# A two-layer graph network on 50,000 nodes: a bulk copy in smaller pieces with another queue order, an edge network at other steps, a longer ring for reloaded rows

## The diff under test

A unit of the copy has five rows per partition in place of six (78 units, not 65), and there are four buffers, not three. SyncE issues the store of unit u ahead of the load of unit u+3, where before the load of unit u+2 came ahead of the store of unit u. The units are dealt out as (1, 1, 0, 1) per quad in stage A, all on VectorE, and two per quad in stage B, one of four of them on VectorE. The pieces of the edge network are issued at other places of the quads' steps on TensorE and ScalarE, each half a step later. The x1 rows reloaded in stage C use a ring of eight quads: the four of the old ring and the four bulk buffers; five quads are loaded ahead, not three, and ScalarE waits for the last bulk stores before it fills the first bulk buffer.

```diff
-BR = 6
-NB = 3
+BR = 5
+NB = 4
...
-A_UNITS = (1, 0, 1, 0, 1)
-B_UNITS = (("pool",), ("pool", "pool"), ("pool", "dve"), ("pool", "pool"))
+A_UNITS = (1, 1, 0, 1)
+B_UNITS = (("pool", "pool"), ("pool", "dve"))
...
+        def xquad_c(q):
+
+            n = len(QUADS[q])
+            if q % 8 < XQ:
+                return xquad(q % 8)[:, 0:n, :]
+            return bulk[q % 8 - XQ][:, 0:n * D].rearrange("p (j d) -> p j d", d=D)
...
         def bulk_turns(sp, step):
             for u, _ in PLAN.get(step, []):
+                store_unit(sp, u)
                 load_unit(sp, u + NB - 1)
-                store_unit(sp, u)
...
             def load_x1_again(q):
                 if q < NQ:
                     pool.wait_ge(bo_x, q + 1)
-                    pool.dma_start(xquad(q), x1_rows(q), accum_op=ALU.add).then_inc(xc_in[q % 4], 16)
+                    pool.dma_start(xquad_c(q), x1_rows(q), accum_op=ALU.add).then_inc(xc_in[q % 8], 16)
 
             for q in range(3):
                 load_x1_again(q)
             add_bulk_done()
+            load_x1_again(3)
+            load_x1_again(4)
             for q in range(NQ):
-                load_x1_again(q + 3)
+                load_x1_again(q + 5)
...
             for q in range(NQ):
-                if q % 2 == 0:
-                    mlp_in(q // 2)
                 messages(q + 1)
-                if q % 2 == 0 and q > 0:
-                    mlp_out(q // 2 - 1)
                 if q + 2 < NQ:
                     sqrt(q + 2, len(QUADS[q + 2]))
-                mlp_hid(q // 2, q % 2)
-                if q == NQ - 1 and q % 2 == 0:
-                    mlp_hid(q // 2, 1)
+                if q > 0:
+                    mlp_hid((q - 1) // 2, (q - 1) % 2)
+                if q % 2 == 0:
+                    if q > 0:
+                        mlp_out(q // 2 - 1)
+                    mlp_in(q // 2)
+            mlp_hid(NO - 1, 0)
+            mlp_hid(NO - 1, 1)
             mlp_out(NO - 1)
...
             def fill_bo(q):
 
                 if q < NQ:
-                    need(act, o4, pairs_to(q - XQ))
-                    nc.scalar.activation(xquad(q), bob[:, None, :].to_broadcast([P, len(QUADS[q]), D]),
+                    if q == XQ:
+                        for i in range(NB):
+                            act.wait_ge(bst[i], 16 * len(range(i, NU, NB)))
+                    need(act, o4, pairs_to(q - 8))
+                    nc.scalar.activation(xquad_c(q), bob[:, None, :].to_broadcast([P, len(QUADS[q]), D]),
                                          ACT.Copy).then_inc(bo_x, 1)
...
             for q in range(NQ):
-                if q % 2 == 0:
-                    mlp_flip(q // 2)
                 flip(q, lambda t: hm[t % 8], hw, 1, sca, tA)
-                if q % 2 == 0 and q > 0:
-                    mlp_second(q // 2 - 1)
...
+                    if i == 0 and q > 0:
+                        mlp_first((q - 1) // 2, (q - 1) % 2)
+                if q % 2 == 0:
+                    if q > 0:
+                        mlp_second(q // 2 - 1)
+                    mlp_flip(q // 2)
```

More of the change, by code:

```diff
@@ L122, in gnn_program @@
         b2c = sb("b2_col", [P, 1])
-        biasT = [sb(f"biasT{i}", [P, 2 * P]) for i in range(2)]
         bob = sb("bo_all", [P, D])
@@ L159, in gnn_program @@
         eT2 = R[:, 3072:3584]
+        biasT = [R[:, 5632 + i * 2 * P:5632 + (i + 1) * 2 * P] for i in range(2)]
         hid = R[:, 3584:5632].rearrange("p (c r e) -> p c r e", c=NC, r=2)
@@ L212, in xquad, with xpair_c @@
             return xr[:, a * D:(a + len(QUADS[q])) * D].rearrange("p (j d) -> p j d", d=D)
+        def xquad_c(q):
[3 more added lines that the diff above has]
+            return bulk[q % 8 - XQ][:, 0:n * D].rearrange("p (j d) -> p j d", d=D)
+        def xpair_c(p):
+            j = p % 2 * 2
+            return xquad_c(p // 2)[:, j:j + 2, :]
         def x1_rows(q):
@@ L224, in gnn_program @@
         s_patch_i = sem("patch_index_ready")
-        xs_in, xd_in, x1_in, xc_in, ov_in = (sems(n, 4) for n in ("xsrc_in", "xdst_in", "x1_in", "x1_again_in", "overlaid"))
+        xs_in, xd_in, x1_in, ov_in = (sems(n, 4) for n in ("xsrc_in", "xdst_in", "x1_in", "overlaid"))
+        xc_in = sems("x1_again_in", 8)
         st_x = sems("x1_stored", XQ)
@@ L634, in _ @@
             act.wait_ge(s_al, 1)
+            fill_bo(3)
+            fill_bo(4)
             for q in range(NQ):
@@ L637, in _ @@
                     copy_v(p)
-                fill_bo(q + 3)
+                fill_bo(q + 5)
         @block.vector
@@ L940, in add_x1 @@
                 dve.wait_ge(wo, p + 1)
-                dve.wait_ge(xc_in[q % 4], 16 * (q // 4 + 1))
-                nc.vector.tensor_tensor(region(p), bank[3 + p % 2][:, :], xpair(p), ALU.add).then_inc(o4, 1)
+                dve.wait_ge(xc_in[q % 8], 16 * (q // 8 + 1))
+                nc.vector.tensor_tensor(region(p).rearrange("p (j d) -> p j d", d=D),
+                                        bank[3 + p % 2][:, :].rearrange("p (j d) -> p j d", d=D), xpair_c(p), ALU.add).then_inc(o4, 1)
             weigh(0)
@@ L1055, in _ @@
                         keys(pair_k[i])
[L1056 to L1060, removed]
+                    if i == 0 and q > 0:
[4 more added lines that the diff above has]
+                    mlp_flip(q // 2)
+            mlp_first(NO - 1, 0)
+            mlp_first(NO - 1, 1)
+            mlp_second(NO - 1)
             for p in pairs_of(NQ - 1):
```

## The program it belongs to

```
h   = relu(layernorm(x))                                  # x: 50000 x 256, f32
x1  = x + relu(segment_sum(wgt * (h @ W)[src], dst))      # 12500 edges, sorted by dst
h   = relu(layernorm(x1))
Q, K, V = h @ Wq, h @ Wk, h @ Wv                          # 8 heads of 32
score = (Q[dst] . K[src]) / sqrt(32) + relu(efeat @ W1 + b1) @ W2 + b2
alpha = softmax of score over the edges of one dst
out = x1 + segment_sum(alpha * V[src], dst) @ Wo + bo
```

## Baseline

| | us |
|---|---|
| median of 3 runs | 892.07 (888.3 to 898.99) |
| the profiled execution: its time, its span | 894.77, 893.0 |
| busy: TensorE, VectorE, ScalarE, GpSimd | 674.8, 580.8, 373.5, 606.8 |
| `out_x<-bulk` in the chain that ended last, share of the span | 29% |
| mean DMA rate over the span | 220 GB/s |

### One profiled run, no edit

The page is one execution under the profiler, slowest core; times in us unless marked ns, Lnnn a source line. Parts: engine busy times, 40 slices in busy tenths (PEclk is TensorE's granted clock), DMA queues, the critical chain, the costliest instruction groups (busy, mean ns, idle before and its releaser), DMA issues.

```text
span 893.0 us, 11661 instructions
## 1 busy us (share of the span) xinstructions
PE 674.8 (76%) x3638; PEld 551.8 (62%) x3638; DVE 580.8 (65%) x1483; ACT 373.5 (42%) x745; POOL 606.8 (68%) x474
## 2 busy tenths in 40 slices
PE   1677777778778189868959598695877799999970
PEld 0455555555556178757848487685656688888750
DVE  6578777786778367857747466672688366668950
ACT  1545544454544086646637375573123122222100
POOL 5777777777773487775767767673455366777885
PEclk9987889987989679997979899797978799999995
DMA  6868988898887648778878797877776956667762
GB/s 191 239 198 238 294 257 251 254 294 280 254 267 239 220 146 282 242 234 275 254 238 258 246 289 242 270 225 219 218 229 217 172 100 132 143 146 158 156 144 79
DMA packets 104090, 196.20 MB, mean 220 GB/s; under 512 B 26330, under 2 KB 75149, under 8 KB 104030
## 3 DMA queue, kind: packets, MB, share of 16 engines
q1 hardware_dynamic: 60818, 134.96, 49.0%
q0 software_dynamic: 31808, 49.13, 22.4%
q10 hardware_dynamic: 11404, 11.36, 3.8%
HBM read 133.16 MB, written 77.47 MB: 236 GB/s over the span
## 4 chain that ended last, share of the span: by engine, by line
DMA 39%; POOL 24%; issue 15%; PE 15%; DVE 5%; SPq 1%; ACT 0%; POOLq 0%; DVEq 0%
DMA out_x<-bulk 29%; PE bank L956 12%; POOL store L428 9%; POOL x_ring L435 6%; POOL bulk L278 3%; DMA store<-in_x,src_gather 3%; POOL store L443 3%; POOL out_x L491 2%; PE bank L960 2%; DMA bulk<-in_x 2%; DMA x_rows<-x_ring 2%; DMA x_ring<-x_rows 1%; SPq L262 1%; DVE aT L753 1%; DVE store L942 1%
## 5 line engine op out<-in xcount | busy, mean ns | idle before, releaser
L278 POOL TENSOR_TENSOR bulk<-bulk,bo_all 128x1536 f32<-128x1536 f32 x44 | 153.8, 3496 | 105.1 <-DMA bulk<-in_x 104.8
L753 DVE TENSOR_TENSOR_SCAN aT<-flags,aT,bank 128x512 f32<-128x512 bf16 (+1 forms) x96 | 115.2, 1241 | 48.3 <-PE bank L960 48.2
L491 POOL DMA_INDIRECT out_x<-store,out_scatter x98 | 101.2, 1033 | 54.8 <-DVE store L942 29.9
L428 POOL DMA_INDIRECT store<-in_x,src_gather x98 | 106.3, 1084 | 34.8 <-issue 29.6
L956 PE MATMUL bank<-W_sb,aT 128*128 128x256 f32 x392 | 108.4, 425 | 27.7 <-DVE x_ring L761 27.7
L714 DVE BATCH_NORM_STATS2 st<-store 128x6 f32<-128x256 f32 x196 | 68.4, 410 | 90.9 <-DMA store<-in_x,src_gather 57.3
L435 POOL DMA_INDIRECT x_ring<-in_x,out_scatter x98 | 103.6, 1057 | 29.9 <-issue 28.6
L443 POOL DMA_INDIRECT store<-x_rows,slot_gather x98 | 103.5, 1056 | 26.7 <-issue 25.4
L956 PEld LDWEIGHTS bank<-W_sb,aT 128*128 128x128 f32 x392 | 78.9, 212 | 46.0 <-issue 35.7
L956 PE MATMUL bank<-Wq_sb,stage 128*128 128x256 f32 x392 | 93.7, 382 | 8.7 <-ACT stage L594 8.6
L956 PE MATMUL bank<-Wk_sb,store 128*128 128x256 f32 x392 | 98.0, 395 | 0.9 <-DVE stage L832 0.9
(11 more groups left out here) (152 smaller groups left out, 1175.3 us busy)
## 6 DMA issues: line engine op xcount, KB each, us to landing
bulk<-in_x SPq DMA_DIRECT2D x65, 768.0 KB, 5.3
out_x<-bulk SPq DMA_DIRECT2D x65, 768.0 KB, 6.8
x_rows<-x_ring SPq DMA_DIRECT2D x24, 512.0 KB, 3.6
x_ring<-x_rows POOLq DMA_DIRECT2D x24, 512.0 KB, 7.1
x_ring<-x_rows ACTq DMA_DIRECT2D x21, 512.0 KB, 5.9
flags<-cont_b SPq DMA_DIRECT2D x48, 128.0 KB, 4.9
stage<-in_src SPq DMA_DIRECT2D x24, 196.0 KB
stage<-in_eattr SPq DMA_DIRECT2D x12, 256.0 KB, 7.0
```

The source lines that it names most:

```text
L278: engine.tensor_tensor(v, v, bob[:, None, :].to_broadcast([P, BR, D]), ALU.add).then_inc(badd[name], 1)
L428: pool.indirect_dma_start(slot(t), None, x, bass.IndirectOffsetOnAxis(ap=sg_i[:, t:t + 1], axis=0)).then_inc(xs_in[q % 4], 16)
L491: pool.indirect_dma_start(out, bass.IndirectOffsetOnAxis(ap=out_i[:, t:t + 1], axis=0), slot(t), None, bounds_check=N - 1, oob_is_err=Fals ...
L753: ins = nc.vector.tensor_tensor_scan(aT[q % 2][:, c, 0:n], flg[q % 4][:, 0:n], bank[c][:, 0:n], first, ALU.mult, ALU.add)
```

## Forecast, written ahead of the run

The prediction took the bulk copy, its stores following one another singly, to set the score stage's end. From 892 us it took 34 (score stage), 5 (flags) and 3 (last stage): 850 us, range 830 to 878.

## Timing with the edit

New time over old: 0.9633, so faster.

The changed kernel takes 859.75 us (median, 856.72 to 866.25) against 893.09 us before: ratio 0.9633, 95% interval 0.9553 to 0.9714, 33 us less. The profiled execution took 859.81 us, its span is 858.0 us.

A forecast was written before the change was run, and what follows sets the result against it.

The forecast's parts named there:

- a unit costs one whole store: Score stage, old order: stores follow singly, one taking 6.81 us, the next chain step beginning 7.22 us after it.
- two stores in flight: Score stage: with the store ahead and a fourth buffer, the transfer rate paces the copy; 338 us become about 304.
- the way to the other side: Rival: two stores lengthen each other and the gathers, VectorE held up twice as often; 904 us; slower by over 1%: 0.06.
- the score stage's term: Attention scores, about 297 to 635 us: stage shrinks to 0.90, 338 us to about 304, 34 us less.
- The bound taken for it: Score stage's DMA rate: 254 GB/s could rise to the first stage's 276 GB/s, shrinking the stage by 254/276.
- the other bound: Score stage: TensorE, busy 39.79 of 50 us, lets the stage shrink to 0.80 of itself.
- The wait of 8.14 us: Flags queued behind the copy's tail: mostly goes, 5 us less, as the copy should end before the softmax.
- The softmax itself: Softmax chain behind the score stage, 635.09 to 690.6 us: stays as it is.
- The ring of eight: TensorE-bound last stage: only GpSimd's tail behind it can shorten, about 3 us less.
- The first stage: Spread edge network acts here, GpSimd issuing gathers nearly all the time, transfers at 0.89: given nothing.

## Looking back

### Why the time came out where the prediction put it, by a mechanism partly another

**The main cause is the order of two issues in one queue.** With the old order put back into the changed kernel it took 900.37 us, 1.0047 of the kernel before; with the new order alone in the kernel before it took 846.52 us, 0.9495 of it, against 859.75 us and 0.9633 for the whole change. So the order carries all of the gain.

**What the store waited for.** The prediction said that the load of a later unit waits for the last store and stands ahead of the next store, so that a unit costs one whole store. That holds for the old order: the stores of six-row units took 6.8 us and followed one another without overlap. But what had to change was the length of the store, not that there was one at a time. A load and a store of 640 KB issued 0.4 us apart in SyncE's queue landed after 4.8 and 5.9 us with the load first, and after 6.6 and 4.1 us with the store first, each time with one store under way. The next pair may start when the store has landed. The Trainium skill, page "DMA: Bandwidth & Descriptors", section "Queues, rings and completion order", says that each DMA engine consumes the descriptors of one issuing engine's ring in order. These landings agree: in either order the one issued first landed sooner. VectorE's waits for a load of the copy, 51.5 us in all before, are gone in the changed kernel.

**Where the mechanism failed: two stores in flight.** The prediction let the gain come from two stores in flight, made possible by the order "and a fourth buffer". With an added wait for the last store to land, so that only one was ever in flight, the changed kernel took 841.47 us (825.15 to 846.04, against 856.72 to 866.25 without that wait), 18 us less, and its score stage (from the x1 rows of the last whole quad in DRAM to the last score) 295.8 us in place of 307.6. The second store in flight costs time. The forecast had named this as the way to the other side: two stores that only lengthen each other. From 310 to 590 us a store took 7.0 us with two in flight and 4.3 us with one, and the copy came no further by it: 47 stores against 49, at 271 against 284 GB/s of all transfers. The changed kernel, and then the same with the added wait:

```profile
out_x<-bulk SPq DMA_DIRECT2D x47, 640.0 KB, 7.0
...
out_x<-bulk SPq DMA_DIRECT2D x49, 640.0 KB, 4.3
```

These kernels' times stand in the order of how often their stores overlap. Of the stores in this stretch whose order the trace tells, 33 of 35 were issued before the one ahead had landed in the changed kernel (859.75 us), 13 of 42 with the new order alone (846.52 us), none of 48 with the added wait (841.47 us). The fourth buffer isn't needed either: the order alone had three. A different dealing of the additions, one of eight on VectorE in place of one of four, left the score stage at 309.7 us, with 31 of 46 stores overlapping. Which part of the change (the fourth buffer, the smaller units, the dealing) makes the stores overlap more than with the order alone was not tried apart. By what path the overlap costs is only indicated: reloaded x1 rows, in ScalarE's queue, landed in 8.9 us with two stores in flight and in 6.9 us with one, and VectorE's waits for their last piece between 300 and 600 us fell from 55.7 to 28.1 us:

```profile
DVE st L734 <- DMA x_ring<-patch_rows: 55.7, 17, 9.1
```

with one store at a time:

```profile
DVE st L736 <- DMA x_ring<-patch_rows: 28.1, 19, 4.2
```

The order alone had 43.5 us of this wait and still a score stage of 297.4 us, so the wait isn't the whole of it.

**The size of the score stage's term.** It was put at 34 us and measured at 32.6 (340.2 to 307.6 us). The bound taken for it failed: the first stage's 276 GB/s was no ceiling, since in stretches the score stage ran at 302 and 304 GB/s after, and at 333 with the order alone. TensorE, forecast as the other bound, got to 47.60 of 50 us in the densest stretch of the stage. The number was near by luck: with one store at a time the changed kernel's stage was 44.4 us shorter than before (340.2 to 295.8 us), and with the order alone 42.8 us, but what the overlapping stores cost brought this back to the 32.6 us.

**The softmax and the flags.** The wait of 8.14 us before the last stage's first scan was to go, worth 5 us; it went (1.15 us are left, for TensorE), and the distance from the last score to that scan fell from 66.7 to 61.3 us, 5.4 us. The softmax itself, forecast to stay, took 58.0 us from its first step to its result in place of 55.5.

**The ring of eight.** It was given 3 us. The last stage did become 3.1 us shorter (192.5 to 189.4 us), but with the order alone and the old ring of four it took 188.5 us. No run shows that the ring of eight brings anything.

**The first stage.** It was given nothing and took 6.1 us more (293.6 to 299.7 us). With the edge network back at its old places it ended at 297.3 us and that kernel took 854.96 to 877.68 us, no telling difference; with the network at its new places and fewer of the score stage's additions on VectorE the stage ended at 295.0 us. Whether the moved network costs anything there stays open, and so does a cost of the 95 rows of the copy in this stage where there were 90, which was not tried alone.

The sum: 32.6 + 5.4 + 3.1 - 6.1 = 35 us of the two spans (893.0 and 858.0), against 34 + 5 + 3 = 42 forecast. Nearly all of what is missing is the first stage, put at nothing.

### What to carry to other kernels

When a chain of waits runs through transfers one after another, look which of two transfers of the same queue the next step waits for, and issue that one first; here swapping two lines was worth 5%, with no buffer added. Then try fewer in flight before more: here a second store under way lengthened each store in the score stage from 4.3 to 7.0 us, and the kernel took 18 us more. A sum that comes out right doesn't show its terms: the stage lengths and the parts tried alone do.

### What was not expected of the hardware

Two issues only 0.4 us apart decided which transfer was the short one: 4.8 us for the load and 5.9 for the store with the load first, 4.1 for the store and 6.6 for the load with the store first. And the share of time that the DMA engines were busy did not tell how much they still could move: 276 GB/s at a share of 0.89 in the first stage before (140 to 190 us), but 302 GB/s at 0.84 in the score stage after (425 to 475 us), and with the order alone 333 GB/s at 0.95 from 340 to 375 us:

```profile
340.00:375.00 35.00, 29.37 (x166) 25.36 (x165) 24.21 (x69) 19.70 (x41) 25.75 (x16) 0.90 0.95 333
```
